# Four recurrent layers as one unrolled schedule over three units of the batch

**Profiler page.** The page is one execution under the profiler, slowest core; times in us unless marked ns, Lnnn a source line. Parts: engine busy times, 40 slices in busy tenths (PEclk is TensorE's granted clock), DMA queues, the critical chain, the costliest instruction groups (busy, mean ns, idle before and its releaser), DMA issues. The chain is left out here.

```text
span 1010.9 us, 17671 instructions
## 1 busy us (share of the span) xinstructions
PE 795.7 (79%) x6019; PEld 511.1 (51%) x6093; DVE 689.5 (68%) x1779; ACT 462.3 (46%) x783; POOL 260.3 (26%) x234
## 2 busy tenths in 40 slices
PE   2577888777877788877897537999978989886697
PEld 2463555445554455544654334555544555555454
DVE  2768978777788877888787666555455665744554
ACT  2256465654666645665566111222325655552221
POOL 1323534432244223432334260000430202001000
PEclk7688999989999899899998757999969999996799
DMA  5500000000000000000000000000000000000001
GB/s 164 119 2 1 1 2 1 2 1 2 1 2 1 1 3 2 1 1 1 2 1 2 1 0 1 0 0 0 1 1 2 2 1 3 1 2 1 0 1 41
DMA packets 21773, 9.30 MB, mean 9 GB/s; under 512 B 13197, under 2 KB 20906, under 8 KB 21690
## 3 DMA queue, kind: packets, MB, share of 16 engines
q1 hardware_dynamic: 19178, 7.41, 2.9%
q10 hardware_dynamic: 2512, 0.79, 0.3%
HBM read 7.15 MB, written 1.05 MB: 8 GB/s over the span
## 5 line engine op out<-in xcount | busy, mean ns | idle before, releaser
L1064 DVE TENSOR_TENSOR eb<-eb,Gs 128x512 f32<-128x512 f32 x128 | 92.6, 725 | 44.7 <-ACT eb L827 23.1
L1922 DVE TENSOR_REDUCE mx<-bank 128x2 f32<-128x512 f32 x128 | 83.8, 687 | 56.6 <-PE bank L1782 56.6
L505 PE MATMUL bank<-hnT,wi 128*128 128x512 f32 x192 | 107.5, 659 | 10.4 <-DVE cv L1036 9.1
L1036 DVE SCALAR_TENSOR_TENSOR cv<-bank,pla,cv 128x510 f32<-128x510 f32 x144 | 107.0, 744 | 3.4
L611 PE MATMUL bank<-eb,dtx 128*32 128x128 f32 x1024 | 56.9, 296 | 60.6 <-DVE eb L1064 60.4
L827 ACT ACTIVATE eb<-bank 128x512 f32<-128x512 f32 x128 | 74.8, 599 | 57.3 <-PE bank L599 48.6
L1782 PE MATMUL bank<-km,q 32*128 32x256 f32 x512 | 77.6, 419 | 21.0 <-ACT Pt L1875 14.0
L1875 ACT ACTIVATE Pt<-bank 128x512 f32<-128x512 f32 x128 | 69.5, 595 | 52.8 <-PE bank L1796 52.7
L1408 ACT ACTIVATE f_sg<-bank 128x512 f32<-128x512 f32 x56 | 33.3, 598 | 130.0 <-PE bank L1330 129.9
L1483 DVE TENSOR_TENSOR f_it<-f_sg,bank 128x512 f32<-128x512 f32 x56 | 38.5, 687 | 74.1 <-PE bank L1330 59.6
L611 PEld LDWEIGHTS bank<-eb,dtx 128*32 128x32 f32 x1024 | 20.6, 110 | 133.3 <-DVE eb L1064 101.7
(11 more groups left out here) (241 smaller groups left out, 1684.2 us busy)
## 6 DMA issues: line engine op xcount, KB each, us to landing
wi_all<-in_W_in SPq DMA_DIRECT2D x1, 1164.0 KB, 10.8
x_tok<-in_x SPq DMA_DIRECT2D x4, 256.0 KB, 14.1
out_x<-x_tok SPq DMA_DIRECT2D x1, 1024.0 KB, 4.5
wo_all<-in_W_out SPq DMA_DIRECT2D x1, 512.0 KB, 9.2
moe_gate<-in_gate SPq DMA_DIRECT2D x1, 512.0 KB
moe_up<-in_up SPq DMA_DIRECT2D x1, 512.0 KB
moe_down<-in_down SPq DMA_DIRECT2D x1, 512.0 KB
wi_all<-in_W_in SPq DMA_DIRECT2D x1, 388.0 KB, 5.6
```

Of the source, the lines that this page charges most:

```text
L505: pe.matmul(bk[:], wi[:, off:off + P], hnT[:], start=True, stop=True).then_inc(w, 1)
L1036: ins = V.scalar_tensor_tensor(acc[:, :, s:], src[:, :, :SEQ - s], pla[:, j:j + 1], acc[:, :, s:], ALU.mult, ALU.add)
L1064: V.tensor_tensor(eb[q][:], eb[q][:], Gs[p][:, c, None, :].to_broadcast([P, 4, CHUNK]), ALU.mult).then_inc(s_M, 1)
L1922: V.tensor_reduce(mx[s][:, :, col], PN[H % NB][:].rearrange("p (c t) -> p c t", c=2), AX.X, ALU.max).then_inc(n_r[H % NB], 1)
```

**Starting point.**

| what | value |
|---|---|
| time, median of 3 | 1017.67 us (1017.42 to 1019.6) |
| the profiled execution | 1012.57 us, span 1010.9 us |
| TensorE matmul busy | 795.7 us (79%) |
| VectorE busy | 689.5 us (68%) |
| ScalarE busy | 462.3 us (46%) |
| GpSimd busy | 260.3 us (26%) |
| granted TensorE clock, mean | 0.9 |

**Reference program.**

```python
h = _layernorm(x, axis=-1) * (1 + ca) + sa
for l in range(N_LAYER):                       # 4 layers
    h = h + _mamba2_layer(_rmsnorm(h, block_norm_w[l]), W_in[l], ...)

def _mamba2_layer(h, Wi, cw, cb, dtb, Alog, Dh, gw, Wo):
    z, xBC, dt = jnp.split(h @ Wi, ...)
    xBC = silu(cb + sum(xp[:, k:k + L, :] * cw[:, k] for k in range(4)))
    xs, Bm, Cm = jnp.split(xBC, ...)
    dt = softplus(dt + dtb)
    dA, dtx = exp(dt * -exp(Alog)), dt[..., None] * xs
    # scan over time: hs = hs * dA + dtx * B;  y = hs . C
    y = y + Dh * xs
    return _rmsnorm(y * silu(z), gw) @ Wo
```

**Patch.** The loop is gone: all steps are listed for n from -2 to 16, and each engine's list at n holds the scan of step n, the head of step n+2, features of step n+1, and gate, norm and output of step n-1. `eb` grows from two buffers to four, and `decay` is listed five slices ahead of `y` instead of two. `hnT`, `dts` and `edec` get two buffers each. The interstate exponential moves from the decay banks into bank PG. The weights are folded in place, those of layers 1 to 3 and all of `W_out` on GpSimd at n = -1. The diff is cut to its core; in the loops only added lines are shown.

```diff
...
-GTAPS = (3,)
...
+STEPS = LAYERS * UNITS
...
-    hnT = sb("hnT", [P, UNIT])
+    hnT = [sb(f"hnT{p}", [P, UNIT]) for p in range(2)]
...
-    eb = [sb(f"eb{i}", [P, 4, CHUNK]) for i in range(2)]
+    eb = [sb(f"eb{i}", [P, 4, CHUNK]) for i in range(EBUFS)]
...
+    for n in range(-2, STEPS + 1):
+        claim(TURN_A, "x1", n + 1)
+        claim(TURN_A, "hT", n + 2)
+        claim(TURN_A, "x2", n + 1)
+        if n == -2:
+            claim(TURN_A, "x3", 0)
+            claim(TURN_A, "x0", 0)
+        for kind in ("z0", "z1", "xt0", "xt1", "bt"):
+            claim(TURN_A, kind, n + 1)
+        if n > -2:
+            claim(TURN_A, "x3", n + 2)
+            claim(TURN_A, "x0", n + 2)
+        for kind, m in (("S", n), ("E", n), ("inter", n), ("out", n - 1), ("G", n + 1)):
+            claim(TURN_G, kind, m)
+        for kind, m in (("dt", n + 2), ("ssq", n - 1), ("cum", n + 2), ("cT", n + 2)):
+            claim(TURN_M, kind, m)
...
+        def weights():
+            g.wait_ge(s_ld, 32)
+            g.wait_ge(s_par, 1)
+            for l in range(1, LAYERS):
+                nc.gpsimd.tensor_scalar(wi_all[:, l, :], wi_all[:, l, :], par[:, l, PBN:PBN + 1], None, ALU.mult)
+            for l in range(LAYERS):
+                for q in range(2):
+                    ins = nc.gpsimd.tensor_scalar(wo_all[:, l, q, :], wo_all[:, l, q, :],
+                                                  par[:, l, PGW + q:PGW + q + 1], None, ALU.mult)
+            ins.then_inc(s_wb, 1)
...
+        for n in range(-2, STEPS + 1):
+            if there(n + 1):
+                taps(n + 1)
+            if there(n - 1):
+                gate(n - 1)
+                root2(n - 1)
+                if n - 1 >= STEPS - UNITS:
+                    finish(n - 1 - (STEPS - UNITS))
+            if there(n + 1):
+                decayed(n + 1)
+            if there(n + 3):
+                root(n + 3)
+            if n == -1:
+                weights()
+            if n == 0:
+                later_constants()
...
+            need(pe, pd_r[q], D // 2)
...
-        def y(n, p, i):
+        def y(D):
+            n, i = divmod(D, 8)
             c, q = i // 2, i % 2
-            at(pe, s_M, 8, n, i + 1)
-            if i == 0 and not first(n):
-                at(pe, s_yt, 1, n - 1, 1)
+            pe.wait_ge(s_M, D + 1)
+            if i == 0:
+                need(pe, s_yt, n)
             for r in range(4):
                 h = 4 * q + r
                 ins = pe.matmul(PY[q][32 * r:32 * r + 32, c * P:(c + 1) * P],
-                                dtx[p][:, c, h * HD:(h + 1) * HD], eb[q][:, r, :], start=True, stop=True)
+                                dtx[n % 2][:, c, h * HD:(h + 1) * HD], eb[D % EBUFS][:, r, :], start=True, stop=True)
...
+        for n in range(-2, STEPS + 1):
+            a, b, c, d = there(n - 1), there(n), there(n + 1), there(n + 2)
             for i in range(8):
                 if i == 0:
...
+                    if b:
+                        S(n)
+                    if c:
+                        xproj(n + 1, 1)
+                elif i == 1:
+                    if c:
+                        xproj(n + 1, 2)
+                    if b:
+                        Einter(n)
+                elif i == 2:
+                    if c:
                         zproj(n + 1, 0)
...
+                    if b:
+                        inter(n)
+                elif i == 3:
+                    if c:
                         zproj(n + 1, 1)
...
+                    if a:
+                        sumsq(n - 1)
+                elif i == 4 and a:
+                    outp(n - 1)
+                elif i == 5 and c:
+                    xturn(n + 1, 0)
+                    xturn(n + 1, 1)
+                elif i == 6 and c:
+                    bturn(n + 1)
+                    G(n + 1)
+                elif i == 7 and d and n > -2:
+                    xproj(n + 2, 3)
+                    xproj(n + 2, 0)
+                if b:
+                    if n == 0 and i == 0:
+                        pe.wait_ge(s_bcr, len(LATE))
+                    y(8 * n + i)
+                decay(8 * n + i + 5)
+                if i == 0 and d:
+                    hT(n + 2)
+                elif i == 1 and d:
+                    dt(n + 2)
+                    if n == -2:
+                        xproj(0, 3)
+                        xproj(0, 0)
+                        late_broadcast(0)
+                elif i == 4 and d:
+                    cum(n + 2)
+                elif i == 6 and d:
+                    cTr(n + 2)
+            if n == -2:
+                late_broadcast(1)
+            elif n == -1:
+                for k in (2, 3, 4):
+                    late_broadcast(k)
...
+        def E(D):
+            if not there(D // 8):
+                return
+            act.wait_ge(pd_w[D % 2], D // 2 + 1)
+            need(act, s_y, D - EBUFS + 1)
+            nc.scalar.activation(eb[D % EBUFS][:].rearrange("p h t -> p (h t)"), PDk[D % 2][:],
+                                 ACT.Exp).then_inc(pd_r[D % 2], 1)
...
+        for n in range(-2, STEPS + 1):
+            a, b, c, d = there(n - 1), there(n), there(n + 1), there(n + 2)
+            E(8 * n + 3)
+            if b:
+                Scopy(n)
+            E(8 * n + 4)
+            if c:
+                tap(n + 1, 1)
+            if d:
                 hnT_copy(n + 2)
...
+            if b:
+                Eint(n)
+            E(8 * n + 5)
+            if n == -2:
+                expv(0)
+                tap(0, 3)
+                tap(0, 0)
+                late_out(0)
+                late_out(1)
+            if c:
+                tap(n + 1, 2)
+            if d and n > -2:
+                expv(n + 2)
+            if a:
+                square(n - 1)
+            E(8 * n + 6)
+            if c:
+                silus(n + 1)
+            E(8 * n + 7)
+            E(8 * n + 8)
+            if c:
+                Btok_copy(n + 1)
+            E(8 * n + 9)
+            if c:
+                Gs_copy(n + 1)
+            if d:
+                expd(n + 2)
+                if n > -2:
+                    tap(n + 2, 3)
+                    tap(n + 2, 0)
+            E(8 * n + 10)
+            if n == -1:
+                for k in (2, 3, 4):
+                    late_out(k)
...
+        for n in range(-2, STEPS + 1):
+            a, b, c, d = there(n - 1), there(n), there(n + 1), there(n + 2)
             for i in range(8):
...
+                if b:
+                    M(8 * n + i)
+                if i == 0 and a:
+                    gate(n - 1)
+                elif i == 1:
+                    if c:
+                        taps(n + 1, 1)
+                elif i == 2:
+                    if d:
+                        dt_bias_add(n + 2)
+                    if n == -2:
+                        taps(0, 0)
+                    if c:
+                        taps(n + 1, 2)
+                elif i == 3:
+                    if b:
+                        yinter(n)
+                    if d:
+                        softplus(n + 2)
+                elif i == 4 and a:
+                    meansq(n - 1)
+                elif i == 5:
+                    if a:
+                        residual(n - 1)
+                        if n - 1 >= LAST:
+                            finish_a(n - 1 - LAST)
+                        if n - 2 >= LAST:
+                            finish_b(n - 2 - LAST)
+                    if d:
+                        split(n + 2)
+                elif i == 6:
+                    if c:
+                        dtx_(n + 1)
+                    if there(n + 3):
+                        if n + 3 < UNITS:
+                            start_unit(n + 3)
+                        squares(n + 3)
+                elif i == 7:
+                    if d and n > -2:
+                        taps(n + 2, 0)
+                    if d:
+                        cT_copy(n + 2)
+                    if there(n + 3):
+                        normal(n + 3)
...
```

More of the change, by code:

```diff
@@ L26 @@
 EPS = 1e-5
-GTAPS = (3,)
-VTAPS = tuple(g for g in range(4) if g not in GTAPS)
+GROUPS = (3, 0, 1, 2)
+STEPS = LAYERS * UNITS
+EBUFS = 4
 PROWS = LAYERS * (4 + 2 + 1) + 1
 PCW, PCB, PGW, PBN, PD_, PDTB, PA_, PLEN = 0, 16, 20, 22, 23, 25, 33, 41
-FREE = 1
 def program(nc, x, W_in, conv_w, conv_b, dt_bias, A_log, D, gate_norm_w, W_out, block_norm_w, final_norm_w,
@@ L168, in mamba @@
     va = [sb(f"va{i}", [P, UC * HEADS]) for i in range(8)]
-    dts = sb("dts", [P, UC, HEADS])
+    dts = [sb(f"dts{p}", [P, UC, HEADS]) for p in range(2)]
     av = sb("av", [P, UC * HEADS])
@@ L172, in mamba @@
     cp = sb("cp", [P, UC, P], BF16)
-    edec = sb("edec", [P, UC, HEADS])
+    edec = [sb(f"edec{p}", [P, UC, HEADS]) for p in range(2)]
     cTs = [sb(f"cTs{p}", [P, UNIT], BF16) for p in range(2)]
@@ L207, in mamba, with layer, rows_of, there @@
         sem(f"s_{n}") for n in "yt yo g gsq ssq ms2 rs2 fin finr".split())
```

(229 more changed lines are left out.)

441 lines of the change are left out of this document (167 added, 274 removed).

**Forecast.** No engine was taken as full: TensorE and VectorE, about 80% busy, wait for each other in each recurrent step. 1017.7 - 45 (fifteen steps 3.0 us shorter) + 2.5 (start) = 975 us, range 952 to 999.

**Effect.** The kernel now needs 5.0% more time.

The changed kernel took 1069.56 us, median of four runs (1064.02 to 1075.58), against 1018.63 us for the kernel before on the same chip. The ratio is 1.0498, with a 95% interval of 1.0419 to 1.0577: slower by 5%, where faster by 4% was forecast.

The account below looks back on a forecast made before the run.

Parts of the forecast that it names:

- Some 25 us of work and 6 us of waiting in a step: Recurrent layers: of a 31.0 us step, TensorE and VectorE each work some 25 us and wait about 6 us.
- A step's end idles 6.95 us, and this goes when features and head get slices of a scan beside them: After the gate, VectorE waits 2.63 us for transposes, 2.41 before the next scan's first multiplication, 1.91 for dt's projection.
- Over half of the wait goes: Recurrent steps: a little over half the wait goes, so a step takes 28.0 us; fifteen steps give 45 us.
- Four buffers let VectorE go on while ScalarE does the SiLUs: Within a step, four exponential buffers let VectorE go on multiplying during ScalarE's SiLUs; no separate size given.
- Filling costs 2 or 3 us: Kernel start: filling a deeper pipeline and folding weights on GpSimd give back 2 or 3 us.
- The way to the other side: TensorE waits on a late semaphore, 1 us more every step, ending at 1034 us; chance of slower 0.07.

Follow-up runs that it names:

- the kernel with the gate early: Changed kernel with VectorE's gate right behind the taps of x0, ahead of the decays' copy, the norm and the next scan's first multiplication: 1105.19 us, ratio 1.0908.
- the kernel with all three moves: Changed kernel, four buffers, with x1's scaling ahead of two exponentials, x0 before x3, and the gate right behind the taps of x0: 1073.31 us, ratio 1.0569.

**Why the prediction was wrong.**

The forecast was 975 us, with a step of 28.0 us for 31.0 and a start 2.5 us longer. Measured: 1069.56 us, slower by 5.0%. Step by step:

**"Some 25 us of work and 6 us of waiting in a step": right.** VectorE was busy 25.3 of 32.0 us.

**"A step's end idles 6.95 us, and this goes when features and head get slices of a scan beside them": wrong, and here the forecast failed first.** The boundary that was read (gate at 350.14 us) was a turn of the loop, which comes two times in the kernel and not fifteen. The 2.41 us "issue" is VectorE's own: `G` was ready at 356.99 us, and VectorE went on at 358.12. TensorE stood 2.61 us in the same way, from 356.8 to 359.4, and VectorE's 1.91 us for `dt` come behind that. At an ordinary boundary, at 287.7 us, the waits for the transposes and for `dt` were 2.01 and 0.55 us. From the gate to `dt` VectorE idled 7.1 and 7.7 us at the two turns and 1.0 to 4.7 us, 2.8 in the mean, at the other twelve boundaries up to 511 us: about 3.5 us a step in all, half of its idle time, where the forecast had all of it there. The waits that the change aimed at did go (for the transposes 15.3 us in 300 before, none after), but others came in their place. Writing out the loops of the kernel before, and nothing else, took it to 1000.63 us (ratio 0.986). That gain belongs to any unrolled version; the new order had less to win than I took it to have.

**"Over half of the wait goes": wrong, and this is the main cause.** VectorE's idle time rose from 6.7 to 11.2 us a step and the step from 32.04 to 34.54 us, 32.5 us in thirteen. I had counted what stands beside what in the lists, and not who waits for whom between them. At each boundary a chain ran through VectorE, TensorE and ScalarE (x0 to x3 are the four channel groups of the convolution, which ScalarE scales and VectorE completes): VectorE's gate, `y` of slice 0 (which needs the bank), the exponential of slice 4 (which needs the buffer that this `y` frees, as slices 0 and 4 share one of four), the scaling of x1 behind it in ScalarE's list, VectorE's taps of x1, the projection of x2, `dt`. With a fifth buffer, a change of one number, the kernel took 1029.61 us (ratio 1.015 for 1.050) and the step 32.20 us. With four buffers and the scaling of x1 moved ahead of the exponentials it took 1039.16 us and the step 32.33 us. Two independent cuts of one link gave back 2.3 and 2.2 of the 2.5 us that the step had lost against the looped kernel. With x0 scaled before x3 as well it took 1018.37 us (ratio 1.006), a step of 31.52 us: level with the kernel before, and still some 2% above that kernel with its loops written out, whose step is 31.29 us; most of those 2% are the longer start. Whether some order of the three units goes below that one stays open; in the best one tried some 3 us a step went into VectorE's work being slowed beside GpSimd's, as the last section shows, and TensorE still waited 3.8 us a step for VectorE's gate.

**"Four buffers let VectorE go on while ScalarE does the SiLUs": right, but of no use alone.** Through the SiLUs from 309.4 to 315.2 us VectorE worked on with no gap of note. The wait came out elsewhere, since the decays run five slices ahead of `y` on a ring of four.

**"Filling costs 2 or 3 us": wrong in size.** Start and end together cost 19.2 us. Of these, 15.0 are there at the first multiplication of a scan, 82.44 us for 67.41. The head of unit 1 (its softplus at 64.8 us and the splitting of its decays up to 71.2) now stands on VectorE ahead of the `dtx` of unit 0 at 71.24 us, which before came at 61.34. This is read from the two traces; no run took the start apart, nor the folding of the weights, which moved to GpSimd there. With x1 and x0 moved ahead the first gate came at 115.75 us for 124.18, so part of it is the same order of taps.

**The way to the other side** was named as a late semaphore in every step, through GpSimd's taps or "the projected taps sharing two banks". It was of the right kind, and the bank is one link of the chain. At 1 us a step, 1034 us and a chance of 0.07 it was priced too low; it came to 2.5 us a step. It could have been followed through the diff, where ScalarE's list has `E(8n+4)` ahead of `tap(x1)`, and `E` waits for `y` four slices back.

**What TensorE's clock added.** Its granted clock from 200 to 500 us was 0.91 for 0.93. As the two levels are 1.2 and 2.4 GHz, 18% of that time was at the lower for 14%. The eight `y` matmuls behind the wait of 2.63 us at 332.22 took 0.63 us, and the next eight, at 337.90, 0.43. It is not so each time: of the eight such waits in those 300 us, four had 0.59 to 0.66 us behind them and four 0.42 or 0.43. With five buffers the clock was 0.94, and with the gate moved early, where TensorE waited 5.3 us, 0.87. That fits a consequence of the waits, which no run tested by itself. In any case it is a small one: half speed costs half of 4% of 300 us at the most, 6 us, some 0.7 us a step.

**What to carry to other kernels.**

When several engines run fixed lists, an order that puts more work side by side is not yet more overlap: write down, for each boundary, what each engine's next entry waits for, and follow it round. A ring of k buffers whose producer runs k or more ahead of its consumer ties the producer's list to the consumer, and everything listed behind that entry waits too; a fifth buffer for four was worth 3.4%. Read idle time from an ordinary step and from a turn of the loop apart; if they differ, unroll first and measure the reordering against that.

**What the runs showed of the hardware.**

Some of VectorE's instructions take up to 2.2 us longer when GpSimd works beside them. The scaling `hn` (128x128, one tensor in SBUF and a column) took 0.27 us at its shortest and up to 2.36 us in the kernel with the gate early. The multiplication `eb` x `Gs` (two tensors in SBUF) mostly took 0.67 to 0.69 us and up to 2.85. The tile's view of the kernel with all three moves gives shortest, median and longest of that multiplication in ns:

```profile
L1080 DVE TENSOR_TENSOR eb<-eb,Gs x128: 673/684/2848, 77.6 to 623.9; 128x512 f32<-128x512 f32 x128
```

Its timelines show one such collision, on VectorE and then on GpSimd:

```profile
330.51 4.52 DVE L1080 TENSOR_TENSOR eb<-eb,Gs 128x512 f32<-128x512 f32 x2
```

```profile
330.46 1.26 POOL L408 TENSOR_TENSOR yt<-yt,yi 128x512 f32<-128x512 f32 x1
331.80 2.68 POOL L413 TENSOR_TENSOR yt<-yt,sz 128x1024 f32<-128x1024 f32 x1
```

Two multiplications that take 1.28 us elsewhere take 4.52 us from 330.51, beside GpSimd's work up to 334.5 us. The taps on VectorE, which read their source from a PSUM bank, kept 0.73 to 0.75 us each in every kernel, with GpSimd busy or not.

The Trainium skill, SBUF — State Buffer, Who interferes with whom, says that VectorE and GpSimd share a pair of ports as an exclusive lock, which VectorE needs for two SBUF inputs while GpSimd reads SBUF, or in its two-port modes, and not with at most one SBUF input outside them. The traces agree for the multiplication (two SBUF inputs, 0.68 to 2.85 us) and for the taps (one, unchanged at 0.73 to 0.75). `hn` fits if it runs in a two-port mode; which mode an instruction ran in no trace shows. So where GpSimd's work falls in a step decides what VectorE's costs, and one call on VectorE moved ahead of three others changed the kernel by 4%, the wrong way.
